# Linear attention with k rotated by tokens, feed forward batch by batch, causal attention on the visible columns

### Which function is being tuned?

```python
# layer 0, attention part, h = adaln(x)
h = ln(conv(gelu(conv(h))) + h, ln0_g, ln0_b)
for i in range(4):                                  # 16 heads of 8 features
    q = gelu(h @ Wq[i] + bq[i]) + 0.21
    k = gelu(h @ Wk[i] + bk[i]) + 0.21
    v = h @ Wv[i] + bv[i]
    z = 1.0 / (q . mean_tokens(k) + 1e-06)          # by heads
    kv = einsum('bhnd,bhne->bhde', rope(k), v) / n
    h = ln(einsum('bhnd,bhde->bhne', rope(q), kv) * z + h, lnA_g[i], lnA_b[i])
x = x + ga * ln(gelu(h @ W1 + b1) @ W2 + b2 + h, ln2_g, ln2_b)
# layer 1, attention part, h = adaln(x)
score = where(causal, (h @ Wq) @ (h @ Wk).T / sqrt(32), 0.0)
score = where(score != 0, score, lowest)
x = x + ga * softmax(score) @ (h @ (Wvdown @ Wvup))
```

### Which lines change?

In the linear attention k is rotated by tokens before the product with v (VectorE multiplies by cosines and, with neighbours swapped, by signed sines, and GpSimd adds), GpSimd adds the four tiles of k up for the mean, and one rotation product is left. The normalised output, q plus 0.21 and the denominator move to ScalarE. The copies of h go, all four layers are unrolled with a new order of steps, and the biases enter PSUM ahead of the products. The loads of the convolutions, of this stage and of the feed forward are issued one block earlier. The feed forward goes batch by batch, one behind the other. The causal attention goes by units of one query tile and two batches, makes its q, k and scores on 32-row tiles, and computes only the columns that a query tile can see; its weights are loaded during the adaln. Semaphores of the first stage are cleared at its end.

```diff
+    signed = sin * np.where(np.arange(D) % 2 == 0, -1, 1).astype(np.float32)
+    out["cos_tok"], out["sin_tok"] = by_tile(cos), by_tile(signed)
...
+    s_w = c.sem("c_s_w")
+
+    def weights(sp):
+        sp.dma_start(w1[:, :, :].rearrange("p k m -> p (k m)"), c.ins["w_conv1"]).then_inc(s_w, 16)
+        sp.dma_start(w2[:, :, :, :].rearrange("p g k m -> p (g k m)"), c.ins["w_conv2"]).then_inc(s_w, 16)
+        sp.dma_start(cols[:, :], c.ins["cols_conv"]).then_inc(s_w, 16)
+
+    with ExitStack() as inner:
+        outer, c.stage = c.stage, inner
+        adaln(c, 0, 0, weights)
+        c.stage = outer
...
+def feed_forward(c, w):
...
+            pe.wait_ge(w.sem, 48)
+            hidden(0)
+            for b in range(NB):
+                if b + 1 < NB:
+                    hidden(b + 1)
+                if b:
+                    by_tokens(b - 1)
+                outputs(b)
+                if b:
+                    by_features(b - 1)
+            by_tokens(NB - 1)
+            by_features(NB - 1)
...
+            def normalised(b):
+                act.wait_ge(s["rs"], b + 1)
+                wait(act, s["back"], b - 1)
+                for t in range(TILES):
+                    last = act.activation(yn[b % 2][:, t, :], psN[b % 2][:, 128 * t:128 * t + 128], ACT.Identity,
+                                          bias=rs[b % 2][:, 3, t:t + 1], scale=rs[b % 2][:, 0, t:t + 1])
+                last.then_inc(s["yn"], 1)
...
+            for b in range(NB):
+                if b + 1 < NB:
+                    for j in range(C):
+                        hidden(b + 1, j)
+                if b:
+                    normalised(b - 1)
+                    result(b - 1)
+            normalised(NB - 1)
+            result(NB - 1)
...
+            for b in range(NB):
+                total(b)
+                scales(b)
+                if b:
+                    result(b - 1)
+            result(NB - 1)
...
 def linear_attention(c):
...
-        "pe": "q0 r3- kv0 t2- o3- x0 a0 kv1 r0 q1 t3- o0 x1 a1 kv2 r1 q2 t0 o1 x2 a2 kv3 r2 q3 t1 o2 a3 x3",
-        "act": "hs0 a123- qg0 kg0 H2- v0 hs1 a120 kg1 v1 qg1 hs2 H3- hs3 a121 kg2 v2 qg2 H0 a122 kg3 qg3 H1 v3",
-        "dve": "n2- kmm3- kvm3- qc0 kc0 y3- n3- kmm0 kvm0 kc1 qc1 y0 n0 kmm1 kvm1 kc2 qc2 y1 n1 kmm2 kvm2 kc3 qc3 y2",
+        ORDER = {
+            "pe": """
+                o3-- q0- t2-- x0- kv1- a0- q1- r0- d0- t3-- o0- a1- x1- kv2- r1- d1- o1- t0- q2- x2- a2- kv3-
+                r2- q3- d2- t1- o2- a3- x3- kv0 r3- d3-""",
+            "act": """
+                na0- zd1- v2- h0- qg2- qp2- kg3- na1- k12- qg3- zd2- h1- v3- qp3- k13- kg0 zd3- v0 na2- h2- qg0
+                v1 kg1 qp0 na3- k10 qg1 zd0 qp1 h3- k11 kg2""",
+            "dve": """
+                qc1- zr0- qs1- yz0- yr0- km1- k01- nb0- rs0- ks2- kc2- zr1- yz1- yr1- nb1- k02- km2- rs1- qc2-
+                qs2- ks3- kc3- zr2- qc3- qs3- yz2- yr2- km3- k03- nb2- rs2- kc0 zr3- ks0 yz3- yr3- nb3- qs0 rs3-
+                k00 km0 qc0 kc1 ks1""",
+            "pool": """
+                ku2- kr2- ku3- kr3- ku0 kr0 ku1 kr1""",
+        }
+
+        def layers(name, step):
...
+                        for j in range(2):
+                            pe.matmul(psK[u][:, j, :], ones[rows, :], bias3[rows, :], start=True, stop=False,
+                                      skip_group_check=True)
...
+                    elif kind == "a":
+                        pe.wait_ge(s["kr"], g + 1)
+                        pe.wait_ge(s["v"], g + 1)
+                        wait(pe, s["h"], g - 1)
+                        for t in range(TILES):
+                            pe.matmul(psA[u][:, 0:D], kc[u][:, t, :], vv[u][:, t, :], start=(t == 0), stop=(t == TILES - 1))
+                        pe.wait_ge(s["ku"], g + 1)
+                        pe.matmul(psA[u][:, 2 * D:3 * D], ku[u][:, :], c.ones_n[:, :], start=True, stop=True).then_inc(s["a"], 1)
+                    elif kind == "r":
+                        pe.wait_ge(s["k0"], g + 1)
+                        pe.wait_ge(s["km"], g + 1)
+                        pe.matmul(psA[u][:, D:2 * D], c.rot[:, :], kvm[u][:, 0, :], start=True, stop=True).then_inc(s["r"], 1)
...
+                    elif kind == "qp":
+                        wait(act, s["d"], g - 1)
+                        act.wait_ge(s["qg"], g + 1)
+                        act.activation(qp[u][:, :], qg[u][:, :], ACT.Identity, bias=c21[:, 0:1]).then_inc(s["qp"], 1)
...
+                    elif kind == "k1":
+                        wait(act, s["o"], g - 1)
+                        act.wait_ge(s["r"], g + 1)
+                        act.activation(kvm[u][:, 1, :], psA[u][:, D:2 * D], ACT.Copy).then_inc(s["k1"], 1)
+                    elif kind == "zd":
+                        wait(act, s["zr"], g - 1)
+                        act.wait_ge(s["d"], g + 1)
+                        den = psK[u][:, 1, :].rearrange("p (h e) -> p h e", e=HD)[:, :, 0]
+                        act.activation(z[u][:, 0, :], den, ACT.Identity, bias=c21[:, 1:2]).then_inc(s["zd"], 1)
+                    elif kind == "na":
+                        wait(act, s["t"], g - 1)
+                        act.wait_ge(s["rs"], g + 1)
+                        for t in range(TILES):
+                            last = act.activation(yn[u][:, t, :], y[u][:, t, :], ACT.Identity, bias=rs[u][:, 3, t:t + 1],
+                                                  scale=rs[u][:, 0, t:t + 1])
+                        last.then_inc(s["na"], 1)
...
+                    if kind == "kc":
+                        dve.wait_ge(s["kg"], g + 1)
+                        wait(dve, s["a"], g - 1)
+                        dve.scalar_tensor_tensor(out=kc[u][:, :, :], in0=kg[u][:, :, :], scalar=0.21, in1=c.cos_tok[:, :, :],
+                                                 op0=ALU.add, op1=ALU.mult).then_inc(s["kc"], 1)
+                    elif kind == "ks":
+                        dve.wait_ge(s["kg"], g + 1)
+                        wait(dve, s["kr"], g - 1)
+                        for j in range(2):
+                            last = dve.scalar_tensor_tensor(out=pairs(ks[u][:, :, :], j), in0=pairs(kg[u][:, :, :], 1 - j),
+                                                            scalar=0.21, in1=pairs(c.sin_tok[:, :, :], j), op0=ALU.add,
+                                                            op1=ALU.mult)
+                        last.then_inc(s["ks"], 1)
...
+                    elif kind == "k0":
+                        dve.wait_ge(s["a"], g + 1)
+                        wait(dve, s["o"], g - 1)
+                        dve.scalar_tensor_tensor(out=kvm[u][:, 0, :], in0=psA[u][:, 0:D], scalar=1.0 / N,
+                                                 in1=c.headmask[:, 0, :], op0=ALU.mult, op1=ALU.mult).then_inc(s["k0"], 1)
...
+                ch = Chain(dve, s_bias)
+                dve.wait_ge(s_c, 80)
+                ch.link(dve.tensor_copy(part[:, :], bias[:, :]))
+                ch.link(dve.scalar_tensor_tensor(out=rest[0][:, :], in0=part[:, :], scalar=c.bias_rows[:, 0:1], in1=bias[:, :],
+                                                 op0=ALU.mult, op1=ALU.add))
+                ch.link(dve.tensor_copy(part[:, :], rest[0][:, :]))
+                ch.link(dve.scalar_tensor_tensor(out=rest[1][:, :], in0=part[:, :], scalar=c.bias_rows[:, 1:2], in1=rest[0][:, :],
+                                                 op0=ALU.mult, op1=ALU.add))
+                dve.wait_ge(s["set"], 1)
+                dve.tensor_scalar(bias3[:, :], rest[1][:, :], c.bias_rows[:, 2:3], None, ALU.mult).then_inc(s["b3"], 1)
...
+                    if kind == "kr":
+                        pool.wait_ge(s["kc"], g + 1)
+                        pool.wait_ge(s["ks"], g + 1)
+                        pool.tensor_tensor(kc[u][:, :, :], kc[u][:, :, :], ks[u][:, :, :], ALU.add).then_inc(s["kr"], 1)
+                        return
+                    ch = Chain(pool, s_ku, 1, g)
+                    pool.wait_ge(s["kg"], g + 1)
+                    wait(pool, s["a"], g - 1)
+                    ch.link(pool.tensor_tensor(ku2[u][:, :, :], kg[u][:, 0:2, :], kg[u][:, 2:4, :], ALU.add))
+                    pool.tensor_tensor(ku[u][:, :], ku2[u][:, 0, :], ku2[u][:, 1, :], ALU.add).then_inc(s["ku"], 1)
                     ch.end()
...
+    feed_forward(c, w)
...
 def causal_attention(c):
...
+    UNITS = [(t, p) for t in range(TILES - 1, -1, -1) for p in range(2)]
...
+        adaln(c, 1, 0, loads)
...
+            for u, (t, p) in enumerate(UNITS):
+                if t < TILES - 1:
+                    pool.memset(sc[u][:, :, 128 * (t + 1):], LOWEST).then_inc(s["fill"], 1)
...
+            def scores(u):
+                t, p = UNITS[u]
+                wait(pe, s["left"], u - 1)
+                wait(pe, s["diag"], u - 1)
+                for j in range(2):
+                    rows = slice(DQ * (2 * p + j), DQ * (2 * p + j) + DQ)
```

(219 more changed lines are left out.)

645 lines of the change are left out of this document (296 added, 349 removed).

### What does the profiler show before the change?

The page is one execution under the profiler, slowest core; times in us unless marked ns, Lnnn a source line. Parts: engine busy times, 40 slices in busy tenths (PEclk is TensorE's granted clock), DMA queues, the critical chain, the costliest instruction groups (busy, mean ns, idle before and its releaser), DMA issues. The chain is left out here.

```text
span 2678.5 us, 59356 instructions
## 1 busy us (share of the span) xinstructions
PE 2447.7 (91%) x21972; PEld 1600.3 (60%) x21972; DVE 2219.4 (83%) x4875; ACT 1605.5 (60%) x2733; POOL 1158.2 (43%) x996
## 2 busy tenths in 40 slices
PE   6699769999977589999999999999999999999996
PEld 3387447888844256666666666665666666666662
DVE  2488557777766789999999999999999999999972
ACT  2133238888843356666666666666676666666661
POOL 0000000000000576666666666765666666666650
PEclk9799879999977799999999999999999999999996
DMA  1000012211100211111111111121112111111110
GB/s 66 4 7 4 8 42 89 71 71 71 64 1 1 92 27 26 30 50 31 47 31 48 30 47 31 24 54 43 31 31 54 25 47 30 28 31 47 29 27 20
DMA packets 45964, 101.48 MB, mean 38 GB/s; under 512 B 11380, under 2 KB 25268, under 8 KB 42487
## 3 DMA queue, kind: packets, MB, share of 16 engines
q1 hardware_dynamic: 45686, 97.77, 12.7%
HBM read 49.38 MB, written 1.18 MB: 19 GB/s over the span
## 5 line engine op out<-in xcount | busy, mean ns | idle before, releaser
L1551 PE MATMUL w_psP<-w_qkv,w_xs 128*128 128x512 f32 x1152 | 607.9, 611 | 41.8 <-DVE w_bb L1676 28.2
L1751 POOL TENSOR_TENSOR w_ab<-w_ab,w_bb 128x512 f32<-128x512 f32 x384 | 485.7, 1273 | 174.4 <-DVE w_bb L1676 174.4
L1756 POOL TENSOR_TENSOR w_ab<-w_ab,w_nrm 128x512 f32<-128x512 f32 x384 | 395.3, 1043 | 112.7 <-DVE w_nrm L67 112.7
L1761 POOL TENSOR_TENSOR w_pb<-w_pb,w_sm 128x768 f32<-128x768 f32 x192 | 282.1, 1469 | 301.4 <-DVE w_sm L1704 301.4
L1616 ACT ACTIVATE w_sq<-w_psP 128x512 f32<-128x512 f32 x384 | 229.4, 597 | 227.0 <-PE w_psP L1551 158.3
L1675 DVE TENSOR_TENSOR w_ab<-w_psP,w_tabs 128x512 f32<-128x512 f32 x384 | 262.6, 684 | 26.0 <-ACT w_sq L1616 15.2
L1557 PEld LDWEIGHTS w_psT<-tables_all,w_ab 128*128 128x128 f32 x1536 | 181.0, 142 | 170.9 <-issue 118.9
L1644 ACT ACTIVATE w_pT<-w_psA 128x512 f32<-128x512 f32 (+1 forms) x384 | 227.6, 593 | 65.4 <-PE w_psO L1600 41.8
L1676 DVE TENSOR_TENSOR w_bb<-w_psP,w_tabs 128x512 f32<-128x512 f32 x384 | 261.5, 681 | 0.0
L1583 PEld LDWEIGHTS w_psA<-tables_all,w_pb 128*96 128x96 f32 (+1 forms) x1536 | 175.9, 134 | 135.4 <-issue 96.8
L1682 DVE TENSOR_REDUCE w_nrm<-w_sq 128x8 f32<-128x512 f32 x384 | 254.4, 673 | 0.9 <-ACT w_sq L1616 0.9
(11 more groups left out here) (282 smaller groups left out, 4738.1 us busy)
## 6 DMA issues: line engine op xcount, KB each, us to landing
w_v_even<-tables_layer SPq DMA_DIRECT2D x72, 256.0 KB, 3.1
e_gb<-gate_rows SPq DMA_DIRECT2D x16, 1024.0 KB, 4.7
w_qkv<-in_w_qkv SPq DMA_DIRECT2D x6, 1536.0 KB, 8.0
w_v_even<-tables_layer SPq DMA_DIRECT2D x72, 128.0 KB, 3.0
e_raw<-in_w_moe SPq DMA_DIRECT2D x32, 256.0 KB, 5.2
w_v_even<-w_v SPq DMA_DIRECT2D x24, 256.0 KB, 3.2
w_xs<-H SPq DMA_DIRECT2D x168, 32.0 KB, 1.8
w_o<-in_w_o SPq DMA_DIRECT2D x6, 512.0 KB, 3.6
```

The source lines that it names most:

```text
L1551: pe.matmul(psP[u % 2][:, :], xs[:, 128 * k:128 * (k + 1)], w_qkv[:, ds(layer % 2, 1), 512 * at:512 * at + 512], start=True, stop=True).th ...
L1751: pool.tensor_tensor(a, a, bb[:, i % 2, :], ALU.add).then_inc(s["ad"], 1)
L1756: pool.tensor_tensor(a, a, nrm[k // 2][:, 1, 8 * (i % 8):8 * (i % 8) + 8].unsqueeze(2).to_broadcast([128, 8, DH]), ALU.mult).then_inc(s["n ...
L1761: pool.tensor_tensor(p, p, sm[k % 2][:, :].unsqueeze(2).to_broadcast([128, PAIRS, KEYS]), ALU.mult).then_inc(s["pn"], 1)
```

### What were the times without the change?

| | before |
|---|---|
| median of 3 runs | 2689.11 us (2688.34 to 2694.43) |
| the profiled execution's own time | 2680.29 us |
| its span in the trace | 2678.5 us |
| TensorE matmul busy | 2447.7 us (91%) |
| VectorE busy | 2219.4 us (83%) |
| ScalarE busy | 1605.5 us (60%) |
| GpSimd busy | 1158.2 us (43%) |

### What was expected?

In the linear attention TensorE was the limit before and VectorE was taken as the next. Savings of 24 + 8 + 4 + 15 + 34 = 85 us, about 2 back, gave 2606 us, range 2575 to 2645.

### What happened to the run time?

Run time went down by 4.1%.

The changed kernel takes 2577.77 us (2574.87 to 2581.02, 4 runs) against 2688.73 us of the kernel before run beside it: a ratio of 0.9589, 95% interval 0.9563 to 0.9616. The medians differ by 111 us. The two profiled executions differ by 101.9 us of span (2678.5 and 2576.6), and all that follows is read from them. The other 9 us come mostly from the profiled execution of the kernel before, which at 2680.29 us was quicker than the four timed beside the changed kernel (2681.08 to 2694.43).

The account below looks back on a forecast made before the run.

Parts of the forecast that it names:

- the convolutions' early weights: Start of the convolutions: earlier loads shorten it by some 4 us, estimated after the like wait at the attention's weights.
- given back elsewhere: Rest of the kernel: about 2 us are lost again for clearing semaphores.
- the new pace of 9.5 to 10 us: Linear attention: VectorE, with 8 us of work and its gaps, limits each batch and layer; 16 times 1.5, 24 us saved.
- two more bias records only become wider: Linear attention, TensorE: two bias records per batch and layer get wider, not dropped, and were left out of the 2.6 us.
- 20 records less: Linear attention, TensorE: 20 of 78 records per batch and layer drop, at about 0.13 us each 2.6 of 11.3 us.
- The start and the end of the linear attention: Ahead of the first gelu: shorter bias preparation with an early load gives back about 8 of 9.4 us.
- The causal attention: right: Causal attention: two-batch units and dropped masked blocks leave 58 of 88 us, 30 saved, plus 4 at the weight load.
- The early load of the weights: Causal attention: 4 us more saved at the weight load.
- The feed forward: right: Feed forward: TensorE and ScalarE pipelined over single batches instead of pairs take some 15 of 53 us off, weights included.
- The strongest way to end slower: Linear attention: single batches run in a row, 304 us instead of 181, kernel about 2750 us; slower at all given 0.05.

### Why the time came out below the forecast

**The result.** The kernel went from 2688.7 to 2577.8 us, 111 us less; 2606 had been forecast, from a sum of 83 us less. The direction and the stages were right, and the range of 2575 to 2645 holds the time, near its low end. The profiles differ by 101.9 us: 48.9 from the linear attention, 37.2 from the causal attention, 15.8 from the feed forward, 2.8 from the convolutions' early weights, 2.7 given back elsewhere. The forecasts were 32, 34, 15, 4 and 2. The largest part is the linear attention, and it is the term that was mis-sized, by 17 us.

**The main cause.** In the linear attention TensorE's work fell from 11.3 to 8.1 us per batch and layer, and VectorE was relieved enough to let most of that show: the pace went from 11.33 to 9.13 us, 35 us over 16 batches and layers. Each of the two was needed. With the 20 dropped records put back as repeats, and the biases put back between the products, a layer took 46.2 us; before it took 45.3 and in the changed kernel 36.5. So without the fall in TensorE's work the rest of the change gains nothing per layer. With q plus 0.21, the denominator and the normalised output put back on VectorE a layer took about 43 us, and TensorE waited for 5 of 30 us. So without those three moves about 2 of the 8.8 us per layer are left.

**The step that failed: the new pace of 9.5 to 10 us.** The prediction left TensorE at 11.3 less 2.6 us, took VectorE as the new limit, with 8 us of work, and set 9.5 to 10 us with its gaps, 24 us in all. The pace is 9.13 us, 35 in all. VectorE is busy for 8.4 to 8.6 us of it, half a microsecond more than was taken, and its gaps are 0.6 or 0.7 us in place of 1.5 to 2. What had been left out is in TensorE's work: "two more bias records only become wider". Put back alone, the biases between the products made a layer 39.6 us, a pace of 9.9, inside what the prediction had set. But there TensorE was busy for 29.4 of 30 us and VectorE for 25.9: TensorE was the nearer limit, and the gaps of VectorE were time in which TensorE worked. So without the saving of the biases this term would have come out as forecast, but for another reason than the one given. In the changed kernel both engines set the pace: TensorE's own 8.1 us leave one microsecond in which it waits, and without the token sum on GpSimd, which relieves VectorE, a layer was 1.26 us shorter.

**What the biases cost.** The prediction counted 20 records less, at 0.13 us each 2.6 us. A record of 128 columns follows the next by 0.111 us (eight in 0.89), so the 20 are worth 2.2. The biases are worth another 0.9: a bf16 record on a few rows behind each fp32 product made the four products last 3.26 us, and two records ahead of them make it 2.35. The extra time lies in the products: a pair of 256-column records lasts 0.46 us until the next pair in a row, and 0.63 until a bias record behind it. The Trainium skill, "TensorEngine Tiling (Array Packing)", section Key Properties, says that a change of tiling mode drains TensorE; the bias records stand on 3 or 32 rows and the products on 128, so the trace agrees with it, but no run here separates the change of rows from the change of data type.

**A cost that was not in the sum.** GpSimd now works next to VectorE, and VectorE instructions with both inputs in SBUF meet it. In the changed kernel one product of q with a table that starts while GpSimd reads k takes 1.22 us, and one that meets nothing 0.66:

```profile
161.92 1.22 DVE L878 SCALAR_TENSOR_TENSOR la_qs<-la_qg,tables_layer 128x512 f32<-128x512 f32 x1
...
177.13 0.66 DVE L878 SCALAR_TENSOR_TENSOR la_qs<-la_qg,tables_layer 128x512 f32<-128x512 f32 x1
```

```profile
161.86 0.73 POOL L953 TENSOR_TENSOR la_ku<-la_kg 128x256 f32<-128x256 f32 x1 [4.69 <-ACT la_kg L828]
162.67 0.79 POOL L954 TENSOR_TENSOR la_ku<-la_ku 128x128 f32<-128x128 f32 x1
```

The long one began 0.06 us behind the GpSimd addition and ended 0.55 us after that addition's end at 162.59, as if it had waited for it. The Trainium skill, "SBUF — State Buffer", section Who interferes with whom, states that a VectorE instruction with two SBUF inputs contends with a GpSimd instruction that reads SBUF, because its second input comes through the read interface that the two share, and calls the shared ports an exclusive lock. The trace agrees. Over the stage the two products of q take 0.97 us each on average. The run without the token sum, which also frees GpSimd for its other step, puts this cost at up to 5 us here (1.26 us in each of four layers).

**The start and the end of the linear attention.** 8 us were forecast; apart from the four layers the stage lost 13.6 (29.5 to 15.8). The first gelu of k comes 9.2 us behind the last output of the convolutions in place of 18.7 (113.04 less 94.30), which is the forecast term; the rest shows at the last layer's end, from its last q gelu to its last output 16.9 us in place of 22.1. What shortened that end wasn't tested.

**The causal attention: right, 37 us against a forecast of 34.** The stretch behind the value weights went from 87.6 to 52.0 us. With all 512 columns computed again it took 63.4, so the visible columns made 11.4 of the 35.6 us; VectorE was busy for 11 us longer then. The other 24 are read from the traces and weren't isolated: before, the second pair of batches had a start of its own of 16.8 us between two copies (816.06 to 832.82), which is gone, and units of two batches took the place of single ones. The granted clock differs as well, 0.74 on average over the stretch before, 0.87 after and 0.78 with all columns, and no run shows what that alone is worth. The early load of the weights made 2.8 us here, where 4 were forecast (4.45 us of waiting before, 1.68 after).

**The feed forward: right.** 15.8 us of the stage, from 60.8 to 45.1, against 15; weights that are there give 4.4 of it (the first gelu 3.2 in place of 7.6 us behind the last output of the linear attention). The other 11 go with the batches one by one, which no run put back.

**The strongest way to end slower did not happen.** The prediction had given 2750 us if single batches ran in a row at 19 us each, 304 us for 16. They overlap: the 16 take 146 us, and TensorE is busy for 93 to 96% of a window of 30 us.

### What carries over to other kernels?

When an engine is busy for all of a window, add up its own timeline by steps, from start to start, ahead of counting what a change drops: here the steps of TensorE fill all of the 11.33 us, and 3.26 of them belong to four products with a small bf16 bias record behind each, of which 0.9 could go. Work taken off the limiting engine shows only as far as the next one has room, so move work off both, and test it by putting each back alone and together. Work sent to GpSimd was not free here for VectorE, whose products read two SBUF operands.

### What did the runs show of the hardware?

- A bf16 record of 256 columns on few rows between fp32 products of 128 rows cost more than its own length: 0.84 us per product and bias, against 0.46 us for a product in a row and 0.26 us for a bias record of twice the width.
- VectorE's product of q with a table took 0.66 to 0.69 us alone and up to 1.51 us against GpSimd, and 0.69 us before, when GpSimd did nothing in this stage.
- VectorE's product that swaps neighbours of k, in two instructions of 256 columns with a step of two, took 0.41 us each on average with the token sum gone and 0.57 with it; as many elements in a row took 0.69 us in one instruction before.
